# Expert outputs are scaled per slot and added to the residual in DRAM by accumulating stores

## The edit

The gates of a row are split into three bfloat16 parts, spread over the slots by the one-hot matrices that place the rows, and summed into one gate for each place of each slot (`slot_gate`). VectorE multiplies by it when it takes a slot's result out of PSUM. The residual is stored to DRAM (`acc_rows`) tile by tile at the end of the graph stage before; slot rows are added to it there by accumulating scatters, each of which waits for the one before, since two slots can hold the same row. Places without a row go to 128 spare rows. At the end the sum is loaded straight into `resid`; scaling and adding there are gone. Biases are still added by a product.

```diff
+            gate_vals = ...("gate_vals", [P, 2 * TILES, 3, SLOTS], BF16)
-        y_rows = nc.dram_tensor("y_rows", [2 * NP + SLOTS * P, D], F32).ap()
+        acc_rows = nc.dram_tensor("acc_rows", [NP + P, D], F32).ap()
...
         def load_results(q, x):
-            q.wait_ge(ml[x].y_stored[0], 16 * ((SLOTS + 1) // 2))
-            q.wait_ge(ml[x].y_stored[1], 16 * (SLOTS // 2))
+            q.wait_ge(ml[x].y_stored[0], mb[x]["by_parity"][0] + 16 * ((SLOTS + 1) // 2))
+            q.wait_ge(ml[x].y_stored[1], mb[x]["by_parity"][1] + 16 * (SLOTS // 2))
+            q.wait_ge(ml[x].acc_stored, 16 + mb[x]["acc_stored"] + 16 * TILES)
             for c, (t0, w_) in enumerate(GROUPS):
-                for which in range(2):
-                    base_ = which * NP
-                    whole = w_ if t0 + w_ < TILES else w_ - 1
-                    q.dma_start(gathered[:, t0:t0 + whole, which, :], y_rows[base_ + t0 * P:base_ + (t0 + whole) * P, :]
-                                .rearrange("(t p) n -> p t n", p=P)).then_inc(y_loaded[c], 16)
...
+                whole = w_ if t0 + w_ < TILES else w_ - 1
+                q.dma_start(resid[:, t0:t0 + whole, :],
+                            acc_rows[t0 * P:(t0 + whole) * P, :].rearrange("(t p) n -> p t n", p=P)).then_inc(y_loaded[c], 16)
...
+        def store_resid(q, x):
+            for r in range(TILES):
+                q.wait_ge(gs.mixed_taken, gb[x]["mixed_taken"] + r + 1)
+                q.dma_start(acc_rows[r * P:(r + 1) * P, :], resid[:, r, :]).then_inc(ms.acc_stored, 16)
... in moe_tensor, after the products that map the slots
+            pe.wait_ge(s.hot_ready, begun["hot_ready"] + 3)
+            for i in range(2 * TILES):
+                ins = pe.matmul(psum[:, 7, 0:3 * SLOTS], place_hot[:, i, :],
+                                gate_vals[:, i, :, :].rearrange("p c k -> p (c k)"), start=i == 0, stop=i == 2 * TILES - 1)
+            ins.then_inc(s.mapped, 1)
... at the end of moe_scalar
-            for c, (t0, w_) in enumerate(GROUPS):
-                a.wait_ge(y_loaded[c], y_loads[c] * (inst + 1))
-                for t in range(t0, t0 + w_):
-                    r_ = LAST if t == TILES - 1 else P
-                    ins = a.activation(gathered[0:r_, t, 1, :], gathered[0:r_, t, 1, :], ACT.Copy,
-                                       scale=gate[0:r_, t, 1:2])
-                ins.then_inc(s.y_scaled, 1)
... in moe_vector
+            v.wait_ge(s.gate_step, begun["gate_step"] + GATE_STEPS["split"])
+            for c in range(3):
+                ins = v.tensor_tensor(gate_vals[:, :, c, :], slot_hot[:], each(gate_parts[:, c], SLOTS), ALU.mult)
+            ins.then_inc(s.hot_ready, 1)
...
-                v.tensor_copy(slot_y[:, parity, :], psum[:, 5, 0:D]).then_inc(s.y_kept, 1)
+                v.tensor_scalar(slot_y[:, parity, :], psum[:, 5, 0:D],
+                                slot_gate[:, k:k + 1] if isinstance(k, int) else slot_gate[:, bass.ds(k, 1)], None,
+                                ALU.mult).then_inc(s.y_kept, 1)
...
+            v.wait_ge(s.mapped, begun["mapped"] + 2)
+            v.tensor_reduce(slot_gate[:], psum[:, 7, 0:3 * SLOTS].rearrange("p (c k) -> p k c", c=3), AX.X, ALU.add).then_inc(
+                s.gate_step, 1)
...
-                    ins = v.scalar_tensor_tensor(resid[0:r_, t, :], gathered[0:r_, t, 0, :], gate[0:r_, t, 0:1],
-                                                 resid[0:r_, t, :], ALU.mult, ALU.add)
-                vstep(v, ins)
-                v.wait_ge(s.y_scaled, begun["y_scaled"] + c + 1)
-                whole = w_ if t0 + w_ < TILES else w_ - 1
-                ins = v.tensor_tensor(resid[:, t0:t0 + whole, :], resid[:, t0:t0 + whole, :],
-                                      gathered[:, t0:t0 + whole, 1, :], ALU.add)
... in moe_pool
             def store(k, parity):
-                p.indirect_dma_start(y_rows, bass.IndirectOffsetOnAxis(target_row[:, k:k + 1], 0),
-                                     slot_y[:, parity, :], None).then_inc(s.y_stored[parity], 16)
+                if k == 0:
+                    p.wait_ge(s.acc_stored, 16 + begun["acc_stored"] + 16 * TILES)
+                else:
+                    p.wait_ge(s.y_stored[1 - parity], begun["by_parity"][1 - parity] + 16 * ((k - 1) // 2 + 1))
+                p.indirect_dma_start(acc_rows, bass.IndirectOffsetOnAxis(target_row[:, k:k + 1], 0),
+                                     slot_y[:, parity, :], None, compute_op=ALU.add).then_inc(s.y_stored[parity], 16)
...
+            p.wait_ge(s.gate_step, begun["gate_step"] + GATE_STEPS["made"])
+            pstep(p, p.tensor_copy(gate_parts[:, 0], gate[:]))
+            for part in range(1, 3):
+                pstep(p, p.tensor_tensor(gate_rest[:], gate[:] if part == 1 else gate_rest[:], gate_parts[:, part - 1], ALU.subtract))
+                ins = p.tensor_copy(gate_parts[:, part], gate_rest[:])
... on the SyncE queue, in the graph stages
                     load_adjacency(sp, x, loads_ahead(sp, x))
+                    if x in ("L1_gnn", "L2_gnn"):
+                        store_resid(sp, x)
```

More of the change, by code:

```diff
@@ L116, in build @@
         expert_pick = keep("expert_pick", [P, E])
-        gate = keep("gate", [P, TILES, 2])
+        gate = keep("gate", [P, 2, TILES])
+        slot_gate = keep("slot_gate", [P, SLOTS])
+        spare_lane = keep("spare_lane", [P, 1])
         rank_down = keep("rank_down", [P, TILES, E])
@@ L266, in build @@
         slot_hot = m5("slot_hot", [P, 2 * TILES, SLOTS], BF16)
+        gate_vals = Area(m5.at)("gate_vals", [P, 2 * TILES, 3, SLOTS], BF16)
+        assert m5.at + 4 * 3 * TILES * SLOTS <= shared_at
         slot_vals = m5("slot_vals", [P, 2 * TILES, 2, SLOTS], BF16)
+        gate_parts = Area(router_at)("gate_parts", [P, 3, 2, TILES], BF16)
+        gate_rest = Area(router_at + 4 * TILES * E)("gate_rest", [P, 2, TILES])
         m6 = Area(normed_at)
@@ L273, in build @@
         assert max(m5.at, m6.at) <= shared_at
-        m4 = Area(shared_at)
-        gathered = m4("gathered", [P, TILES, 2, D])
         sorted_row = Area(normed_at)("sorted_row", [P, TILES, ROW])
@@ L450, in build @@
             r_loaded = sem("moe_r_loaded")
+            x_loaded = [sem(f"moe_x_loaded{i}") for i in range(2)]
+            y_stored = [sem(f"moe_y_stored{i}") for i in range(2)]
             b_spread = sem("moe_b_spread")
@@ L481, in build @@
             y_kept = sem("moe_y_kept")
-            y_scaled = sem("moe_y_scaled")
+            gate_step = sem("moe_gate_step")
+            acc_stored = sem("moe_acc_stored")
         for x in moe_layers:
[L484 to L487, removed]
+            ml[x] = ms
         if moe_layers:
@@ L1399, in build @@
                 for x, kh in (("L1_ffn", 8), ("L2_ffn", 4))}
-        y_loads = [32, 32, 64]
+        y_loads = [16, 16, 32]
         TURNS = list(range(0, TILES, 2))
@@ L1405, in build @@
         SPLIT_DOWN = {"L1_ffn": True, "L2_ffn": False}
+        GATE_STEPS = {name: i + 1 for i, name in enumerate(("made", "split", "in_slots"))}
         moe_counts = dict(w_loaded=16 * E, down_loaded=16 * E, b_spread=16 * 6, sel_ready=2, item_ready=len(TURNS) + 1, item_hi=len(TURNS),
-                          logits=1, gap=1, gap_exp=1, chosen=1, counted=1, placed=1, rows_stored=16, hot_ready=2, mapped=1,
+                          logits=1, gap=1, gap_exp=1, chosen=1, counted=1, placed=1, rows_stored=16, hot_ready=3, mapped=2,
                           sources_ready=1, x_turned=SLOTS, w_hi=2 * SLOTS, w_lo=2 * SLOTS, xt_hi=SLOTS,
                           xt_lo=SLOTS, h_ready=2 * SLOTS, silu_kept=0, h_kept=2 * SLOTS, h_turned=2 * SLOTS, ht_hi=SLOTS,
-                          ht_lo=SLOTS, ht_kept=SLOTS, down_hi=SLOTS, down_lo=SLOTS, y_ready=SLOTS, y_kept=SLOTS, y_scaled=NG)
+                          ht_lo=SLOTS, ht_kept=SLOTS, down_hi=SLOTS, down_lo=SLOTS, y_ready=SLOTS, y_kept=SLOTS, gate_step=len(GATE_STEPS), acc_stored=16 * TILES)
         for i, x in enumerate(moe_layers):
             mb[x] = {name: i * n_ for name, n_ in moe_counts.items()}
-            mb[x].update(r_loaded=32 * i)
+            mb[x].update(r_loaded=32 * i, by_parity=[16 * i * ((SLOTS + 1) // 2), 16 * i * (SLOTS // 2)])
         def load_router(q, x):
@@ L1471, in load_results @@
         def load_results(q, x):
-            q.wait_ge(ml[x].y_stored[0], 16 * ((SLOTS + 1) // 2))
-            q.wait_ge(ml[x].y_stored[1], 16 * (SLOTS // 2))
+            q.wait_ge(ml[x].y_stored[0], mb[x]["by_parity"][0] + 16 * ((SLOTS + 1) // 2))
+            q.wait_ge(ml[x].y_stored[1], mb[x]["by_parity"][1] + 16 * (SLOTS // 2))
+            q.wait_ge(ml[x].acc_stored, 16 + mb[x]["acc_stored"] + 16 * TILES)
             for c, (t0, w_) in enumerate(GROUPS):
-                for which in range(2):
-                    base_ = which * NP
-                    whole = w_ if t0 + w_ < TILES else w_ - 1
```

(47 more changed lines are left out.)

## The program it belongs to

```python
def _L1_ffn_ref(x, Wr, br, W1, b1, W2, b2):     # E=8 experts, K=2, D=256, F=1024
    ...
    gates = jax.nn.softmax(t @ Wr + br, axis=-1)
    top_vals, top_idx = jax.lax.top_k(gates, K)
    top_vals = top_vals / top_vals.sum(axis=-1, keepdims=True)
    combine = jnp.einsum('tk,tke->te', top_vals, jax.nn.one_hot(top_idx, E))
    for e in range(E):
        h = jax.nn.relu(t @ W1[e] + b1[e])
        out = out + combine[:, e:e + 1] * (h @ W2[e] + b2[e])
# L2_ffn: the same routing; h = silu(g) * u with 512 hidden units
x = x + _L0_gnn_ref(_layernorm(x), ...)
x = x + _L0_ffn_ref(_layernorm(x), ...)
x = x + _L1_gnn_ref(_layernorm(x), ...)
x = x + _L1_ffn_ref(_layernorm(x), ...)
x = x + _L2_gnn_ref(_layernorm(x), ...)
x = x + _L2_ffn_ref(_layernorm(x), ...)
x = x + _L3_gnn_ref(_layernorm(x), ...)
x = x + _L3_ffn_ref(_layernorm(x), ...)
```

## Where the time went without the edit

| what | us or share |
|---|---|
| median of 3 runs (lowest, highest) | 1307.09 (1302.32, 1308.5) |
| profiled execution, own time | 1303.41 |
| span of the profiled execution | 1301.7 |
| TensorE matmul (PE) busy | 1101.3 (85%) |
| VectorE (DVE) busy | 792.3 (61%) |
| ScalarE (ACT) busy | 557.3 (43%) |
| GpSimd (POOL) busy | 336.0 (26%) |
| mean granted TensorE clock | 0.915 |
| chain that ended last: PE / issue / DVE / DMA | 61% / 16% / 9% / 5% |

### Its profile

One profiled execution on the slowest core, in us unless ns is written; L12 is line 12 of the kernel. 1 busy time (PEld: TensorE's weight loads), 2 busy tenths in 40 slices (PEclk: granted clock), 3 DMA queues, 4 the chain that ended last, 5 costly groups with the idle time before them and its releaser, 6 DMA issues.

```text
span 1301.7 us, 20236 instructions
## 1 busy us (share of the span) xinstructions
PE 1101.3 (85%) x6536; PEld 952.8 (73%) x6568; DVE 792.3 (61%) x1746; ACT 557.3 (43%) x911; POOL 336.0 (26%) x286
## 2 busy tenths in 40 slices
PE   6669997399999964897599998499989995888998
PEld 4548997288888853897377776389978994778886
DVE  8876565666666638674666664744554676554443
ACT  1134333276777633772355563343333343443110
POOL 2141331122332212540133332013302233061011
PEclk9869998599999985897699999699999997889999
DMA  8503833611111122605211111422114212041010
GB/s 292 185 3 117 306 105 104 224 33 32 32 38 34 32 78 88 255 22 184 74 49 44 44 46 54 154 68 78 43 65 160 83 35 101 1 122 32 25 33 29
DMA packets 58330, 114.14 MB, mean 88 GB/s; under 512 B 8919, under 2 KB 40069, under 8 KB 57493
## 3 DMA queue, kind: packets, MB, share of 16 engines
q1 hardware_dynamic: 47764, 90.58, 20.3%
q0 software_dynamic: 7648, 19.77, 4.8%
q10 hardware_dynamic: 2848, 2.88, 0.6%
HBM read 91.26 MB, written 21.95 MB: 87 GB/s over the span
## 4 chain that ended last, share of the span: by engine, by line
PE 61%; issue 16%; DVE 9%; DMA 5%; POOL 4%; ACT 2%; SPq 1%; POOLq 0%; another core or an unknown queue 0%; DVEq 0%; ACTq 0%
PE psum L571 14%; PE psum L573 13%; PE psum L572 13%; PE psum L1577 7%; PE psum L750 3%; PE psum L1560 3%; POOL probs L1068 3%; PE psum L1175 2%; DMA x_rows<-normed 2%; PE psum L1553 1%; DVE normed L595 1%; PE psum L1540 1%; POOL sorted_rows L2410 1%; DVE stats L578 1%; PE psum L622 1%
## 5 line engine op out<-in xcount | busy, mean ns | idle before, releaser
L1797 DVE TENSOR_TENSOR w_up_lo<-expert_w,w_up_hi 128x1024 fp32r<-128x1024 f32 x116 | 142.0, 1225 | 82.0 <-ACT w_up_hi L1627 78.2
L968 DVE TENSOR_TENSOR pt_lo<-psum,pt_hi 128x512 fp32r<-128x512 f32 x132 | 81.1, 641 | 138.3 <-ACT pt_hi L861 138.3
L1068 POOL TENSOR_TENSOR probs<-probs,adj_rows 128x1354 f32<-128x1354 f32 x33 | 96.0, 2908 | 250.7 <-ACT probs L831 250.7
L571 PE MATMUL psum<-values_hi,pt_hi 128*128 128x256 f32 x484 | 142.7, 295 | 12.7 <-DVE pt_lo L968 12.6
L861 ACT CAST pt_hi<-psum 128x512 fp32r<-128x512 f32 x132 | 68.7, 551 | 183.3 <-PE psum L750 175.4
L1627 ACT CAST w_up_hi<-expert_w 128x1024 fp32r x116 | 121.3, 1048 | 42.0 <-DVE target_row L1787 26.7
L573 PE MATMUL psum<-values_hi,pt_lo 128*128 128x256 f32 x484 | 137.8, 285 | 0.0
L572 PE MATMUL psum<-values_lo,pt_hi 128*128 128x256 f32 x484 | 137.4, 284 | 0.0
L1886 POOL DMA_INDIRECT y_rows<-slot_y,target_row x58 | 57.3, 988 | 270.7 <-DVE slot_y L1824 270.7
L1577 PE MATMUL psum<-expert_w,ht_rest 128*128 x464 | 110.4, 381 | 0.8 <-ACT ht_rest L1656 0.8
L571 PE MATMUL psum<-w_up_hi,xt_hi 128*128 128x512 f32 x232 | 108.9, 469 | 1.5 <-issue 1.1
(11 more groups left out here) (409 smaller groups left out, 2834.6 us busy)
## 6 DMA issues: line engine op xcount, KB each, us to landing
adj_rows<-in_adj SPq DMA_DIRECT2D x30, 677.0 KB, 4.6
expert_w<-in_L_ffn_W SPq DMA_DIRECT2D x16, 1024.0 KB, 10.5
expert_w<-in_L_ffn_Wgu SPq DMA_DIRECT2D x8, 1024.0 KB, 8.4
adj_t_rows<-in_adj_t SPq DMA_DIRECT2D x10, 677.0 KB, 8.0
gathered<-y_rows SPq DMA_DIRECT2D x8, 512.0 KB, 5.7
expert_w<-in_L_ffn_Wd SPq DMA_DIRECT2D x8, 512.0 KB, 10.2
routed_raw<-in_f_routed_out SPq DMA_DIRECT2D x4, 1024.0 KB, 9.1
mask_dram<-mask_bias SPq DMA_DIRECT2D x10, 338.5 KB, 6.3
```

What stands on the lines that cost most here:

```text
L571: eng.matmul(o, lhs[0], rhs[0], start=start, stop=False)
L968: v.tensor_tensor(pt_lo[:, n_ % NPT, 0:w_ * P], psum[:, turn_bank(x, n_), 0:w_ * P], pt_hi[:, n_ % NPT, 0:w_ * P].bitcast(F32), ALU.subtra ...
L1068: ins = p.tensor_tensor(probs[:, r % NPROB, 0:N], probs[:, r % NPROB, 0:N], adj_rows[:, r % NADJ, :], ALU.mult)
L1797: v.tensor_tensor(up_lo_of[x][parity][:, :, cols], up_w[:, e, :, cols].rearrange("p o k n -> p (o k) n"), up_hi_of[x][parity][:, :, cols]. ...
```

## Measured

Change in run time: +0.66%.

The kernel became slower: 1315.57 us median of 8 runs against 1307.07 us for 8 runs of the kernel before, a ratio of 1.0066 with a 95% interval of 1.0051 to 1.0081. The profiled execution's span went from 1301.7 to 1316.8 us.

The account below looks back on a forecast made before the run. The prediction took TensorE to set the pace in both expert stages, with the change touching only their tails. 18.5 us removed and about 7.5 us added gave net 11 us faster: 1296 us, range 1286 to 1311 us.

Parts of the forecast that it names:

- storing a slot's rows runs beside TensorE's work on GpSimd's queue: Both expert stages: TensorE sets the pace, with down products 5.73 us apart in the second; storing runs beside it.
- the change touches the path only in the tail of each stage: Ends of both expert stages: some 9.5 us removed in the first and 9 us in the second.
- 4 to 5 us would stay under it: Expert slots: an accumulating store's 2.4 us was expected to become 4 to 5 us, under the slot's period.
- The scenario named for the slow side: Second stage: 7 us accumulating stores make slots 7.2 us, 29 slots lose 43 us; slower by over 0.5% had chance 0.16.
- 18.5 us of savings: Tails of both expert stages: halved result loads, and scaling and adding gone, remove 18.5 us.
- 5 us for accumulation and order: Last stores read, add and wait for the one before: 2 us added in the first stage, 3 us in the second.
- One term of that: First stage's tail: the 2.46 us from the last load's landing to the statistics fall away.
- The gates' products at entry: Stage entries: three more masked products and 22 small matmuls, mostly under the first row load, leave 0.7 us a stage.
- The residual's stores at the end of the graph stages: End of the graph stages, ahead of the row store: costing perhaps 0.5 us a stage.

## Afterwards

### Why the prediction was wrong

The forecast was 1296 us, 11 us faster, with a range of 1286 to 1311; measured were 1315.57 us against 1307.07 us, 8.5 us slower (ratio 1.0066, interval 1.0051 to 1.0081).

**Main cause.** In the second expert stage the row load of a coming slot stands on GpSimd's queue behind the store of a finished one. The accumulating store holds GpSimd for 1.58 us, the plain one for 0.99 us, so the load starts 0.6 us later. There it meets VectorE's subtraction of the weights' high part, both of whose inputs lie in SBUF, and in about every second slot (13 of 25) the load then takes 1.93 us instead of 0.97 us. The load had 0.7 us to spare, and behind such a store it ends 1.6 us later than before; TensorE, which turns the next slot's rows ahead of this slot's products, waits. It waited 13 times in that loop, once behind each long load: 10.5 us for the rows and 5.4 us in the products that start after them. Before, it did not wait for rows in that loop at all. Two slots take 12.9 us (stores at 700.35 and 713.25 us) instead of 11.5 us (2 x 160.8 / 28), and from first to last store the stage takes 182.8 us instead of 160.8 us. With the load issued a slot earlier, and nothing else altered, the stage took 160.1 us and the kernel 1291.96 us, against 1305.57 us for the kernel before on that chip.

**The step that failed.** The prediction said that storing a slot's rows runs beside TensorE's work on GpSimd's queue and that the change touches the path only in the tail of each stage; so it put the loops over the slots at nothing. The loop of the second stage took 22.0 us more. It asked only whether an accumulating store would land within a slot's period, and judged that 4 to 5 us would stay under it. It landed in 3.8 us, so that much was right, and stores that go one at a time cost next to nothing: the trace has a single wait of GpSimd for the store before, 2.9 us at the end of the second stage. But the prediction did not ask what stands behind the store on the same engine, and how much time that has left. No duration of GpSimd's own was in the sum. The scenario named for the slow side (a landing of 7 us, 1339 us) was a slowdown by another mechanism.

**What held.** The tails, from the last slot's store to the next norm, shrank from 25.06 to 17.75 us and from 24.18 to 15.11 us: 16.4 us, where 18.5 us of savings less 5 us for accumulation and order were forecast, so 13.5 us. (One term of that is misread by a hair: from the end of the last load, 498.05 us, to the statistics at 500.54 are 2.49 us and not 2.46.) The gates' products at entry were put at 0.7 us a stage; with the load ahead, the stretch from the row store to the first slot's store was 0.4 and 0.5 us longer than before. In the changed kernel's own profile it was 2.2 and 1.4 us longer. But the two runs of the kernel before with memsets, which have no gates at all, took 41.6 and 41.8 us for this stretch in the second stage against 39.9 us, 1.8 and 1.9 us more; so the gates' 0.7 us cannot be told from the variation between executions. The first stage's loop, where a slot lasts 7.6 us, did not change (213.0 and 213.1 us). The residual's stores at the end of the graph stages left no loss that could be told from that variation either. With the loop's loss gone by the earlier load, the kernel was 13.6 us faster than the kernel before on its chip, near the 11 us that were forecast, so the rest of the sum was about right.

**The rivals.** With plain stores in place of accumulating ones, and all gates in place, the kernel took 1292.83 us, so the gates are not the cause. With stores that accumulate one at a time but the load ahead of them it took 1291.96 us, so their waits are not. With nothing but some 0.9 us of memsets behind each plain store the kernel before went from 1305.57 to 1328.63 us, its second stage's loop grew by 19.4 us, and 12 of 25 loads became long; so GpSimd's time is enough by itself, though this delay was longer than the 0.6 us of the change. A quarter of a microsecond of such delay made no load of the second stage long and its loop 2.5 us longer, the first loop 1.1 us shorter, but the whole kernel 6.6 us slower; what lies outside the loops of that is unexplained. How much of the loss the later start alone would make, without the longer load, was not separated. An estimate from the figures above is that it would make little: 0.6 us is within the 0.7 us that the load had to spare, and TensorE waited for rows behind long loads alone.

### What to carry to other kernels

Before an instruction on a queue is made longer, look at the one behind it: what waits for that one, and how much earlier than needed does it finish? A load that shares an engine with stores is better issued as soon as its buffer is free, ahead of a store that waits for a result, and not in the order in which slots finish: here that alone took the loop of the second stage from 182.8 to 160.1 us. And ask of a small shift in time what the shifted instruction will now run beside.

### What was not expected of the hardware

An accumulating scatter of 128 rows of 1 KB cost GpSimd 1.58 us to issue where a plain one cost 0.99 us, and landed in 3.8 us where a plain one took 2.4 us. GpSimd's DMA queue carried 13,216 packets instead of 7,648 with the same 19.77 MB: 5,568 more for 58 stores, 96 each.

An indirect load whose issue on GpSimd began 0.16 us into a 1.23 us VectorE subtraction ended 0.86 us after that subtraction's end (702.24 + 1.93 against 702.08 + 1.23). Those that began ahead of one, 0.34 to 0.85 us in the loop of the kernel before, took 0.97 us, and with the delay of a quarter of a microsecond one that began 0.09 us ahead took 0.98 us. In the first stage it went the other way: a load that used to start inside such a subtraction took 1.27 to 1.37 us, and with the longer store ahead of it starts when that subtraction is over and takes 0.99 us. The Trainium skill, "SBUF — State Buffer", section "Who interferes with whom", says that a VectorE instruction with two inputs in SBUF contends with a GpSimd instruction that reads SBUF, and that issue order decides which of the two blocks. The traces agree on the load's side, with 1.93 us behind the start of the subtraction against 0.97 us ahead of it. On VectorE's side they show no blocking: with a load ahead of it the subtraction kept its 1.22 to 1.23 us. The same section tells of a probe in which `tensor_tensor` did not stall DMAs. For these indirect loads, whose row numbers lie in SBUF, the measurement is otherwise, and it decides.
